# Softmax attention on one core: order of the score and value products on TensorE, and a probability ring of six blocks

## The edit

TensorE takes the blocks two at a time: three score pairs ahead of the loop, and then by turns four score pairs and the value products of two blocks. Each set of value products now waits by itself for the exponentials of its block (before, only the last two did). The probability ring has six blocks. The work, the tiles and the three PSUM buffers of the scores stay as they are.

```diff
-    RING = 4
+    RING = 6
...
-                    if n >= N - 2:
-                        pe.wait_ge(exp_done, 2 * n + 2)
+                    pe.wait_ge(exp_done, 2 * n + 2)
                     if kc == c:
                         pe.wait_ge(masked, int(masks[n]))
...
-                scores(0, 0)
-                scores(0, 1)
-                for n in range(N + 1):
-                    if n + 1 < N:
-                        scores(n + 1, 0)
-                    if n:
-                        values(n - 1)
-                    if n + 1 < N:
-                        scores(n + 1, 1)
+                for m in range(3):
+                    scores(*divmod(m, 2))
+                for i in range(0, N, 2):
+                    for m in range(2 * i + 3, 2 * i + 7):
+                        if m < 2 * N:
+                            scores(*divmod(m, 2))
+                    for n in range(i, min(i + 2, N)):
+                        values(n)
```

## What the kernel has to compute

```python
q = _rms(heads(wq), qn_w)
k = _rms(heads(wk), kn_w)
v = heads(wv)
scores = jnp.einsum('bhqd,bhkd->bhqk', q, k) * HD ** (-0.5)
causal = jnp.tril(jnp.ones((T, T), bool))
scores = jnp.where(causal[None, None], scores, -jnp.inf)
attn = jax.nn.softmax(scores, axis=-1)
ao = jnp.einsum('bhqk,bhkd->bhqd', attn, v).transpose(0, 2, 1, 3).reshape(B, T, C) @ wo.T
```

## Baseline

| | |
|---|---|
| time, median of 3 | 2959.95 us (2955.86 to 2960.35) |
| the profiled execution's own time | 2958.73 us |
| its span | 2957.0 us |
| granted TensorE clock over the span, mean | 0.935 of full speed |
| score products of the stage, first to last start | 1167.8 to 2177.8 us |
| busy over the whole span: TensorE / ScalarE / VectorE / GpSimd | 2598.5 / 1493.3 / 786.1 / 470.8 us |

### Its profile

How to read it: one execution, slowest core, us unless ns; L and a number is a source line. 1 busy time by engine, 2 the same in 40 slices (tenths; PEclk the granted TensorE clock), 3 DMA queues, 4 the chain that set the end, 5 groups by cost and what they waited for, 6 DMA issues and landing times. The chain is left out here.

```text
span 2957.0 us, 35009 instructions
## 1 busy us (share of the span) xinstructions
PE 2598.5 (88%) x13324; PEld 1403.6 (47%) x13324; DVE 786.1 (27%) x1774; ACT 1493.3 (50%) x2164; POOL 470.8 (16%) x497
## 2 busy tenths in 40 slices
PE   6878399985867775999999999999969999999999
PEld 3657288873445553222222222222224656556655
DVE  3445322225636663210120121021110211112111
ACT  1222022212324453999999999999952222232221
POOL 0133400007623441100100010010001000000000
PEclk8989699997878886999999999999979999999999
DMA  5922266642101225200210120010030000000000
GB/s 211 421 92 73 101 249 234 233 165 75 40 22 63 73 88 136 67 19 10 69 31 16 33 61 19 10 39 18 8 115 17 22 22 22 0 22 22 15 8 8
DMA packets 102451, 217.97 MB, mean 74 GB/s; under 512 B 16748, under 2 KB 54892, under 8 KB 99708
## 3 DMA queue, kind: packets, MB, share of 16 engines
q1 hardware_dynamic: 96140, 198.95, 20.0%
q0 software_dynamic: 6144, 16.79, 1.8%
HBM read 126.02 MB, written 89.72 MB: 73 GB/s over the span
## 5 line engine op out<-in xcount | busy, mean ns | idle before, releaser
L1614 ACT ACTIVATE sm_prob<-sm_s 128x1024 f32<-128x1024 f32 (+3 forms) x1152 | 985.3, 1135 | 43.0 <-PE sm_s L1576 37.4
L1592 PE MATMUL sm_o<-sm_prob,s_vx 128*17 128x512 f32 (+3 forms) x4608 | 569.2, 566 | 15.3 <-POOL sm_prob L1556 8.2
L1576 PE MATMUL sm_s<-sm_qst,sm_kst 50*128 50x512 f32 (+3 forms) x2304 | 493.2, 468 | 36.2 <-DMA sm_qst<-shT 24.5
L1576 PEld LDWEIGHTS sm_s<-sm_qst,sm_kst 50*128 50x128 f32 x2304 | 208.8, 185 | 588.6 <-ACT sm_prob L1614 523.0
L1556 POOL TENSOR_SCALAR_AFFINE_SELECT sm_prob<-sm_prob 128x512 f32<-128x512 f32 x128 | 82.0, 640 | 903.2 <-ACT sm_prob L1614 903.2
L1627 DVE COPY sm_o_sb<-sm_o 128x512 f32<-128x512 f32 x32 | 22.1, 692 | 608.6 <-PE sm_o L1592 607.5
L1631 DVE RECIPROCAL sm_o_n<-sm_den 128x512 f32<-128x512 f32 x32 | 107.3, 3353 | 277.4 <-DMA sm_den<-den 277.4
L1930 DVE SCALAR_TENSOR_TENSOR s_xres<-f_dn,f_we,s_xres 128x192 f32<-128x192 f32 x128 | 47.5, 414 | 494.1 <-PE f_dn L1793 494.1
L1592 PEld LDWEIGHTS sm_o<-sm_prob,s_vx 128*17 128x17 f32 x4608 | 76.5, 95 | 163.3 <-issue 128.2
L696 PE MATMUL ex_u<-ex_xT,ex_w 128*128 128x256 f32 x624 | 142.9, 383 | 0.0
L735 ACT ACTIVATE ex_hid<-ex_u,ex_w 128x256 f32<-128x256 f32 x78 | 32.7, 470 | 216.8 <-PE ex_u L696 216.8
(11 more groups left out here) (285 smaller groups left out, 3156.0 us busy)
## 6 DMA issues: line engine op xcount, KB each, us to landing
xs<-l_zeros SPq DMA_DIRECT2D x16, 2176.0 KB, 49.5
ex_w<-w2s SPq DMA_DIRECT2D x39, 640.0 KB, 5.8
ex_w<-in_w SPq DMA_DIRECT2D x39, 514.0 KB, 3.7
ex_xt<-xs SPq DMA_DIRECT2D x39, 256.0 KB, 2.7
xs<-ex_y SPq DMA_DIRECT2D x39, 256.0 KB, 2.4
kT<-pq_turned SPq DMA_DIRECT2D x8, 1024.0 KB, 4.4
qT<-pq_turned SPq DMA_DIRECT2D x8, 1024.0 KB, 4.1
sm_kst<-kT SPq DMA_DIRECT2D x64, 128.0 KB, 3.1
```

The source lines that it names most:

```text
L1576: last = nc.tensor.matmul(ps_s[m % PAIRS][:, a, q0:], kst[64 * a:64 * a + 50, g % 2, pair, kc * CH + j * P:kc * CH + (j + 1) * P], qst[64 ...
L1592: last = nc.tensor.matmul(ps_o[u % 2][32 * h:32 * h + VW, q0:], vx[:, kc, j, (g * GH + h) * VW:(g * GH + h + 1) * VW], prob[:, n % RING, h ...
L1614: nc.scalar.activation(prob[:, n % RING, 2 * pair:2 * pair + 2, q0:], ps_s[(2 * n + pair) % PAIRS][:, :, q0:], ACT.Exp).then_inc(exp_done, 1)
```

## Forecast, written ahead of the run

ScalarE and TensorE were taken as nearly tied, with the lengthened score-buffer loop (3.95 against 3.66 us) binding full blocks. Losses of 49 and 13 us, less 10 given back, made 52 us slower: about 3010 us, range 2962 to 3045.

## Measured

The kernel now needs 1.2% more time.

The changed kernel takes 2993.7 us (median of 4 runs, 2988.2 to 2999.66), the kernel before 2960.15 us (median of 4): a ratio of 1.0117, 95% interval 1.0094 to 1.0139, that is 33.6 us slower. The profiled execution has a span of 2990.7 us, and the granted clock of TensorE is 0.939 over it (before 0.935).

A forecast was written before the change was run, and what follows sets the result against it.

The forecast's parts named there:

- The loop: Attention stage, end of one exponential to end of the fourth after: 3.95 us for two full blocks, against 3.66 us before.
- two value sets: In the loop, the value products of two blocks in one go: 1.9 us, a little under twice 0.98.
- the handoffs: In the loop, passing work between TensorE and ScalarE: an estimated 0.15 us.
- the loss for a pair of full blocks: Attention stage: 0.29 us lost for each of 168 pairs of full blocks, 49 us in all.
- The pairs of a full and a diagonal block: Attention stage: 112 such pairs lose an estimated 0.12 us each, 13 us in all.
- 10 us of ScalarE's waits: Attention stage: 10 us of ScalarE's idle time given back, as the longer run hides the masks behind a full block's value products.
- the sum 52: Whole kernel: 52 us slower, from 49 and 13 us lost and 10 us given back.
- The most that could be had: Attention stage: at best some 40 us, as ScalarE idles only 37.8 us ahead of its wide exponentials.
- the length of an exponential: In the loop, a wide exponential: 1.03 us, from 385 ns at 256 columns and 596 at 512.

## Review

### Why the prediction was right, and what in it was off

**The direction and the cause were right.** The prediction said that the kernel would be slower, about 3010 us in a range of 2962 to 3045, because the score pair behind a run of two value sets comes too late for ScalarE (a value set is the value products of one block). The kernel went from 2960.15 to 2993.7 us (ratio 1.0117, 1.0094 to 1.0139). The main cause, as the runs show it: ScalarE sets the pace of this stage at about 0.915 us an exponential, the scores have three buffers, and a run of two value sets holds TensorE for 1.84 us between one score pair and the next. That makes a loop of 3.89 us for two full blocks, where four exponentials need 3.66. With the old order put back, but the larger ring and the added waits kept, the kernel took 2956.92 us: the order alone costs. With the new order kept and each run of two full blocks cut to 1.42 us, by leaving out half of one value set, the two blocks took 3.67 us and the kernel 2953.77 us: it is the length of the run and not its presence. With runs of three blocks and nothing left out it took 3230.03 us, of which a part came with a lower granted clock of TensorE.

**The loop was right within 0.06 us.** It runs from the end of one exponential to the end of the fourth after it. Foretold were 0.42 us for the first score pair, 1.9 for two value sets, and 1.63 for the second score pair, an exponential and the handoffs, 3.95 us in all. Measured are 0.43 (from the start of the released score pair to the values), 1.84, and 1.62 (from the second score pair to the next one that an exponential releases), 3.89 us. The 0.15 us in it for handoffs stood on no row; the 1.62 us less a score pair of 0.43 and an exponential of 1.02 leave 0.17 for them. The two value sets in one go are a little tighter than was forecast, and so the loss for a pair of full blocks is 0.23 us and not 0.29 (0.21 by the distance of ScalarE's starts): for 168 pairs 36 to 39 us and not 49.

**The pairs of a full and a diagonal block lost nothing.** The forecast gave each 0.12 us, 13 us in all. Four such pairs in a row take 12.93 us, before 12.97. The likely reason, which no run tested by itself, is that the narrower diagonal block cuts the run: where a run of two full blocks lasts 1.91 us, those with the three narrower diagonal blocks last 1.70, 1.49 and 1.27 us in the trace after. This step was an estimate without a row, and was the weaker one. The forecast also gave back 10 us of ScalarE's waits: the full blocks lose 36 to 39 us, the stage got 34.6 us longer, so some 4 us came back at most. Without the 13 us, and with 39 for 49, the sum 52 becomes 29, and the measured 33.6 lies between the two. That the two estimates without a row, 13 lost and 10 given back, nearly cancel in the forecast, as what was measured in their place also nearly does, is luck.

**The most that could be had was rightly called small.** ScalarE was already idle for little of the stage, and for less than the forecast took: of the 38 us ahead of its wide exponentials, 17 lie ahead of the first one, and the change left these as they were (16.96 us before, 17.50 us after). With half of the value products' columns left out in every second full block, so that the loop is short enough, the new order is a little faster than the kernel before (2953.77 us against 2958.11, ratio 0.9973, 0.9962 to 0.9984), and the old order with the same columns left out is not (2955.37 us, ratio 0.9995, 0.9982 to 1.0009). So the longer run seems to give something back when it doesn't hold up the scores: 2 us by the medians, 6 us by the ratios, and ScalarE's idle time ahead of all its exponentials was 34.9 us against 41.0 in the two traces.

The forecast took the length of an exponential from two narrower ones (385 and 596 ns), which by its own working give 1.02 us and not the 1.03 it wrote; in the rounds after the change the wide ones last 1.02 to 1.05 us. The Trainium skill, "ScalarE: Activation LUTs", section "What ACT_TABLE_LOAD costs", gives an ACTIVATE with immediate scale and bias 186 ns plus 0.833 ns an element. By these figures 1024 elements would take an estimated 1039 ns, and this trace agrees (a mean of 1033 ns after the change). The same section of the Trainium skill lets back-to-back ones overlap by about 93 ns, which would make an estimated 946 ns from start to start; the trace before has 3.66 us for four, about 915 ns, so the measurement decides.

**What stays open.** That more score buffers would take the loss away was not tried, so the part that the number of three plays rests on the order of the waits in the trace: three score buffers of two 128 x 512 tiles and two accumulators are eight such tiles, and no stage of this kernel holds more. Why the clock fell in some rounds of three blocks was not taken apart either.

### What to carry to other kernels

Before grouping an engine's work into longer runs, write down the loop that goes through the ring of buffers: here from the end of one exponential over a score pair, the whole run, and the next score pair to the end of the exponential of that pair. If it is longer than the work of the engine that sets the pace in the same number of steps, the run costs the difference each time round, and more slots in another ring don't help. Read the pace of a pipelined engine from the distance of its starts, because a short stall shows only in part as idle time: here 18.6 us of the loss stood in the trace as more busy time of ScalarE and 15.9 us as more idle time, and the row of its most frequent shape alone showed nearly nothing.

### What the runs showed of the hardware that was not expected

The mean of a wide exponential is shorter in the slower kernel: 1217 ns before, where the scores are mostly there in time, and 1033 ns after, where one exponential in each round waits for them. All 1152 exponentials together show the opposite, 985.3 us of busy time before and 1003.9 us after, because they overlap less.

Runs of three blocks cost more than their loop, because the granted clock of TensorE fell: a round of three full blocks took 6.58 to 6.67 us at 1.00 and 8.05 us at a mean of 0.79. A mean in between comes from stretches at two levels, 1.2 and 2.4 GHz, as the granted clock (the number behind POOL's) of three neighbouring stretches of this kernel shows:

```profile
1268.00:1272.00 4.00, 2.81 (x22) 0.96 (x14) 0.25 (x1) 2.92 (x4) 0.64 (x1) 1.00 0.13 18
1272.20:1275.50 3.30, 3.18 (x18) 0.92 (x22) 2.12 (x1) 2.04 (x4) 0.63 (x1) 0.50 0.08 19
1275.60:1285.80 10.20, 7.85 (x68) 3.05 (x64) 1.83 (x2) 8.40 (x11) 0.63 (x1) 1.00 0.06 13
```

Before the stretch at 0.50 TensorE had been waiting for ScalarE ahead of each of three score pairs, 0.44 to 0.53 us each, as its timeline in this kernel shows, and the run of value products that came next took 3.79 us, where that of one round earlier, whose blocks are all of full width, took 2.77:

```profile
1266.44 2.77 PE L1591 MATMUL sm_o<-sm_prob,s_vx 128*17 128x512 f32 x24
1269.14 0.91 PE L1576 MATMUL sm_s<-sm_qst,sm_kst 50*128 50x384 f32 x6
1270.48 0.39 PE L1576 MATMUL sm_s<-sm_qst,sm_kst 50*128 50x256 f32 x2 [0.44 <-ACT sm_prob L1612]
1271.40 0.39 PE L1576 MATMUL sm_s<-sm_qst,sm_kst 50*128 50x256 f32 x2 [0.53 <-ACT sm_prob L1612]
1272.32 0.80 PE L1576 MATMUL sm_s<-sm_qst,sm_kst 50*128 50x512 f32 x2 [0.53 <-ACT sm_prob L1612]
1273.04 3.79 PE L1591 MATMUL sm_o<-sm_prob,s_vx 128*17 128x512 f32 x24
```

The Trainium skill, "TensorE: Matmul & The Clock Gate", section "Part 1: The HAM clock gate", names these two levels and calls the setting of the gate binary; the stretches at 1.00 and 0.50 agree with that. The score pair of 0.80 us, against 0.50 at full clock, falls into the stretch at 0.50.
